# Norms, a row sum and row factors moved to ScalarE, the recurrent residual moved into PSUM

### What does this kernel compute?

```python
def attn0(x):                                  # H = 16 heads of HD = 16
    xn = rms(x, g1)
    Q, K, V = (xn @ W.T).reshape(b, s, 16, 16) # for Wq, Wk, Wv
    Q1, Q2 = split(elu(Q)); K1, K2 = split(elu(K))
    kv1, kv2 = (einsum('bshe,bshd->bsed', K_, V) * SCALE)   # over heads, per position
    attn = einsum(Q1, kv1) - lmb * einsum(Q2, kv2)
    attn = (1 - LAMBDA_INIT) * rms(attn, g2)
    attn = rms(attn, g3) + attn
    return gelu(attn @ W1.T) @ W2.T + attn

def stack(x, ...):                             # once forward, once on the flipped sequence
    h = x
    for i in range(4):
        z, ht = sigmoid(h @ Wz[i].T + bz[i]), tanh(h @ Wh[i].T + bh[i])
        h_new = linear_scan(clip(1 - z), z * ht)
        if i > 0: h_new = h_new + h
        h = layernorm(h_new, gamma, beta)
    return h

x = x + attn0(layernorm(x))
x = x + layernorm(x) @ ternary(weight).T
x = x + concat(stack(fwd), stack(bwd)) @ fusion_W + fusion_b
x = x + gelu(layernorm(x) @ w1 + b1) @ w2 + b2
```

### What does the change do?

The layer norms into xn, n2, n3 and fn are computed on ScalarE as scale and bias; GpSimd makes the bias (minus mean times the inverse root), with two more operations each. The sum of squares of a row is taken by the Square activation itself. The g3 row becomes one factor row on ScalarE, so that VectorE has one product. The lambda factor is put on kv by ScalarE. Keys and values come in lane order out of the projection, so q and k pass elu in one operation. GpSimd's residual addition in M is gone; TensorE transposes the previous state into the same PSUM bank on top. The schedule of pieces stays as it was.

```diff
+            def affine_one(rs, mv, add, neg, step, root, done, s, i):
+                nc.gpsimd.tensor_tensor(rs[:, 1:2], mv[:, 0:1], consts[:, MINUS, 0:1], ALU.mult).then_inc(neg.sem, 1)
+                inv_sqrt(rs[:, 0:1], mv[:, 1:2], 1, add, step, root, s, i)
+                pool.wait_ge(neg.sem, neg.at(s, i))
+                pool.wait_ge(root.sem, root.at(s, i))
+                nc.gpsimd.tensor_tensor(rs[:, 1:2], rs[:, 1:2], rs[:, 0:1], ALU.mult).then_inc(done.sem, 1)
...
-            def m_scan(s, arg):                     # GpSimd
-                if u >= CHAINS:
-                    nc.gpsimd.tensor_tensor(gh[:, u % 2, c], gh[:, u % 2, c], hs[:, u % CHAINS, c], ALU.add)\
-                        .then_inc(M["res"].sem, 1)
...
+            def a_kv(s, j):                         # ScalarE
+                act.wait_ge(A["kvr"].sem, A["kvr"].at(s, 2 * j + 1))
+                nc.scalar.activation(second, second, ACT.Copy, scale=neg_lam[:, 0:1]).then_inc(A["kv"].sem, 1)
...
-                nc.scalar.activation(sq[:, 1], at[:, :], ACT.Square).then_inc(A["sq3"].sem, 1)
+                nc.scalar.activation(sq[:, 1], at[:, :], ACT.Square, accum_out=r3[:, 0:1])\
+                    .then_inc(A["ms3"].sem, 1)
+            def a_rmsc(s, j):                       # ScalarE
+                act.wait_ge(A["r3"].sem, A["r3"].at(s, j))
+                act.wait_ge(A["at2"].sem, A["at2"].at(s, j - 1))
+                nc.scalar.activation(g3f[:, :], g3_row, ACT.Copy, scale=r3[:, 1:2], bias=1.0)\
+                    .then_inc(A["gf"].sem, 1)
+            def a_n2(s, j):                         # ScalarE; xn, n3 and fn alike
+                act.wait_ge(A["rs2"].sem, A["rs2"].at(s, j))
+                act.wait_ge(A["t3"].sem, A["t3"].at(s, j - 1))
+                nc.scalar.activation(n2[:, :], x2[:, j % 2], ACT.Identity, scale=b_rs[:, 0, 0:1],
+                                     bias=b_rs[:, 0, 1:2]).then_inc(A["n2"].sem, 1)
...
-                nc.vector.scalar_tensor_tensor(qe[:, :], em[:, 0:D], 1.0, a0[:, 0:D], ALU.subtract, ALU.max)
-                nc.vector.scalar_tensor_tensor(ke[:, :].rearrange("p (e h) -> p h e", e=HD),
-                                               em[:, D:].rearrange("p (h e) -> p h e", e=HD), 1.0,
-                                               a0[:, D:].rearrange("p (h e) -> p h e", e=HD),
-                                               ALU.subtract, ALU.max).then_inc(A["elu"].sem, 1)
+                nc.vector.scalar_tensor_tensor(qk[:, :], em[:, :], 1.0, a0[:, :], ALU.subtract, ALU.max)\
+                    .then_inc(A["elu"].sem, 1)
...
-            def a_rmsb(s, j):                       # VectorE
-                nc.vector.tensor_reduce(r3[:, 0:1], sq[:, 1], AX_X, ALU.add).then_inc(A["ms3"].sem, 1)
             def a_rmsc(s, j):                       # VectorE
-                dve.wait_ge(A["r3"].sem, A["r3"].at(s, j))
+                dve.wait_ge(A["gf"].sem, A["gf"].at(s, j))
...
-                nc.vector.scalar_tensor_tensor(at2[:, :], g3_row, r3[:, 1:2], at[:, :], ALU.mult, ALU.mult)\
-                    .then_inc(A["u"].sem, 1)
-                dve.wait_ge(A["u"].sem, A["u"].at(s, j))
-                nc.vector.tensor_tensor(at2[:, :], at2[:, :], at[:, :], ALU.add).then_inc(A["at2"].sem, 1)
+                nc.vector.tensor_tensor(at2[:, :], at[:, :], g3f[:, :], ALU.mult).then_inc(A["at2"].sem, 1)
...
             def m_turn(s, u):                       # TensorE
-                    pe.wait_ge(M["res"].sem, M["res"].at(s, C * (u - CHAINS) + C - 1))
+                pe.wait_ge(M["scan"].sem, M["scan"].at(s, C * u + C - 1))
+                terms = (gh[:, u % 2], hs[:, u % CHAINS])[:1 if u < CHAINS else 2]
...
-                            last = nc.tensor.transpose(tu[t][:, (j % 2) * D + c * P:(j % 2) * D + (c + 1) * P],
-                                                       gh[:, u % 2, c, j * P:(j + 1) * P], eye[:, :])
+                            for n, term in enumerate(terms):
+                                last = nc.tensor.matmul(tu[t][:, (j % 2) * D + c * P:(j % 2) * D + (c + 1) * P],
+                                                        term[:, c, j * P:(j + 1) * P], eye[:, :], is_transpose=True,
+                                                        start=n == 0, stop=n == len(terms) - 1)
```

More of the change, by code:

```diff
@@ L235, in build @@
         a_mv = sb("a_mv", NT, 2)
-        a_rs = sb("a_rs", NT)
+        a_rs = sb("a_rs", 2, NT)
         xnT = sb("xnT", C, P)
         em = sb("em", 2 * D)
-        qe = sb("qe", D)
-        ke = sb("ke", D)
+        qk = sb("qk", 2 * D)
         ve = sb("ve", D)
@@ L250, in build @@
         at2 = sb("at2", D)
+        g3f = sb("g3f", D)
         attT = sb("attT", C, P)
@@ L255, in build @@
         b_mv = sb("b_mv", 2, 2)
-        b_rs = sb("b_rs", 2)
+        b_rs = sb("b_rs", 2, 2)
         n2 = sb("n2", D)
@@ L277, in build @@
         f_mv = sb("f_mv", NT, 2)
-        f_rs = sb("f_rs", NT)
+        f_rs = sb("f_rs", 2, NT)
         fnT = sb("fnT", C, T)
@@ L292, in build @@
         A = {n: event("a_" + n, k, e) for n, k, e in (
-            ("bn1", NJ, nc.vector), ("mv1", NJ, nc.vector), ("rs1a", PAIR, nc.gpsimd), ("rs1", PAIR, nc.gpsimd),
-            ("xn", NJ, nc.vector), ("t1", NJ, nc.tensor), ("e1", NJ, nc.scalar), ("qkv", NJ, nc.tensor),
+            ("bn1", NJ, nc.vector), ("mv1", NJ, nc.vector), ("neg1", PAIR, nc.gpsimd),
+            ("rs1a", PAIR, nc.gpsimd), ("rs1b", PAIR, nc.gpsimd), ("rs1", PAIR, nc.gpsimd),
+            ("xn", NJ, nc.scalar), ("t1", NJ, nc.tensor), ("e1", NJ, nc.scalar), ("qkv", NJ, nc.tensor),
@@ L295, in build @@
             ("relu", NJ, nc.scalar), ("v", NJ, nc.scalar), ("exp", NJ, nc.scalar), ("elu", NJ, nc.vector),
-            ("kvp", 2 * NJ, nc.vector), ("kvr", 2 * NJ, nc.vector), ("kv", NJ, nc.vector), ("wp", 2 * NJ, nc.vector),
+            ("kvp", 2 * NJ, nc.vector), ("kvr", 2 * NJ, nc.vector), ("kv", NJ, nc.scalar), ("wp", 2 * NJ, nc.vector),
             ("w", 2 * NJ, nc.vector), ("sq", NJ, nc.scalar), ("ms", NJ, nc.vector), ("r2a", NJ, nc.gpsimd),
-            ("r2", NJ, nc.gpsimd), ("at1", NJ, nc.vector), ("at", NJ, nc.vector), ("sq3", NJ, nc.scalar),
@@ L299, in build @@
[L299 removed]
+            ("r2", NJ, nc.gpsimd), ("at1", NJ, nc.vector), ("at", NJ, nc.vector), ("ms3", NJ, nc.scalar), ("r3a", NJ, nc.gpsimd), ("r3", NJ, nc.gpsimd), ("gf", NJ, nc.scalar),
             ("at2", NJ, nc.vector), ("xa", NJ, nc.gpsimd), ("t2", NJ, nc.tensor), ("e2", NJ, nc.scalar),
             ("w1", NJ, nc.tensor), ("gelu", NJ, nc.scalar), ("w2", NJ, nc.tensor), ("x2", NJ, nc.vector),
[L302 removed]
@@ L303, in build @@
-            ("n2", NJ, nc.vector), ("t3", NJ, nc.tensor), ("e3", NJ, nc.scalar), ("ffn", NJ, nc.tensor),
-            ("x3", NJ, nc.vector), ("bn3", NJ, nc.vector), ("mv3", NJ, nc.vector), ("rs3a", NJ, nc.gpsimd),
-            ("rs3", NJ, nc.gpsimd), ("n3", NJ, nc.vector), ("t4", NJ, nc.tensor),
+            ("bn2", NJ, nc.vector), ("mv2", NJ, nc.vector), ("neg2", NJ, nc.gpsimd), ("rs2a", NJ, nc.gpsimd), ("rs2b", NJ, nc.gpsimd),
+            ("rs2", NJ, nc.gpsimd), ("n2", NJ, nc.scalar), ("t3", NJ, nc.tensor), ("e3", NJ, nc.scalar), ("ffn", NJ, nc.tensor),
@@ L306, in build @@
+            ("x3", NJ, nc.vector), ("bn3", NJ, nc.vector), ("mv3", NJ, nc.vector), ("neg3", NJ, nc.gpsimd), ("rs3a", NJ, nc.gpsimd),
+            ("rs3b", NJ, nc.gpsimd), ("rs3", NJ, nc.gpsimd), ("n3", NJ, nc.scalar), ("t4", NJ, nc.tensor),
             ("e4", NJ, nc.scalar))}
@@ L310, in build @@
             ("a", UC, nc.scalar), ("keep", NJ, nc.gpsimd), ("nb", UC, nc.vector), ("clip", UC, nc.vector), ("scan", UC, nc.vector),
-            ("res", UC - CHAINS * C, nc.gpsimd), ("t", UNITS * 2, nc.tensor), ("bn", UT, nc.vector),
+            ("t", UNITS * 2, nc.tensor), ("bn", UT, nc.vector),
             ("mv", UNITS, nc.vector), ("rsa", UNITS, nc.gpsimd), ("neg", UNITS, nc.gpsimd),
@@ L315, in build @@
         Fv = {n: event("f_" + n, k, e) for n, k, e in (
-            ("bn", NJ, nc.vector), ("mv", NJ, nc.vector), ("rsa", PAIR, nc.gpsimd), ("rs", PAIR, nc.gpsimd),
-            ("n", NJ, nc.vector), ("xb", PAIR, nc.gpsimd), ("t", PAIR * C, nc.tensor), ("e", PAIR * C, nc.scalar),
+            ("bn", NJ, nc.vector), ("mv", NJ, nc.vector), ("neg", PAIR, nc.gpsimd),
+            ("rsa", PAIR, nc.gpsimd), ("rsb", PAIR, nc.gpsimd), ("rs", PAIR, nc.gpsimd), ("n", NJ, nc.scalar), ("xb", PAIR, nc.gpsimd), ("t", PAIR * C, nc.tensor), ("e", PAIR * C, nc.scalar),
             ("g", PAIR * G, nc.tensor), ("hid", PAIR * G, nc.scalar), ("o", NJ, nc.tensor), ("out", NJ, nc.vector))}
@@ L387, in inv_sqrt, with affine_tiles @@
                 nc.gpsimd.tensor_tensor(out_ap, out_ap, neg_half[:, 0:n], ALU.pow).then_inc(done.sem, 1)
+            def affine_tiles(rs, mv, add, neg, step, root, done, s, i):
+                nc.gpsimd.tensor_tensor(rs[:, 1], mv[:, :, 0], consts[:, MINUS, 0:NT], ALU.mult).then_inc(neg.sem, 1)
```

(95 more changed lines are left out.)

6 lines of the change are left out of this document (removed).

### What did one profiled run look like?

The page is one execution under the profiler, slowest core; times in us unless marked ns, Lnnn a source line. Parts: engine busy times, 40 slices in busy tenths (PEclk is TensorE's granted clock), DMA queues, the critical chain, the costliest instruction groups (busy, mean ns, idle before and its releaser), DMA issues.

```text
span 5569.0 us, 59857 instructions
## 1 busy us (share of the span) xinstructions
PE 4516.0 (81%) x16642; PEld 2763.9 (50%) x16642; DVE 5080.9 (91%) x8345; ACT 2811.2 (50%) x4923; POOL 2894.2 (52%) x2852
## 2 busy tenths in 40 slices
PE   2467788888888888888887888888888888888898
PEld 1334454554555445555554555455455545555555
DVE  7999999999999999999999999999999999998552
ACT  1245455555545555455555545555554555545453
POOL 2345555564655646555555555556465564655331
PEclk7678899999999999999999999999999999999999
DMA  1000000000000000000000000000000000000000
GB/s 72 4 4 4 4 8 8 5 8 5 8 9 8 8 5 4 9 8 9 5 9 4 8 9 8 8 5 8 5 8 9 8 8 5 4 8 4 4 4 12
DMA packets 35609, 46.90 MB, mean 8 GB/s; under 512 B 1440, under 2 KB 34336, under 8 KB 34848
## 3 DMA queue, kind: packets, MB, share of 16 engines
q1 hardware_dynamic: 34368, 39.09, 2.1%
q10 hardware_dynamic: 864, 3.35, 0.2%
HBM read 25.66 MB, written 16.78 MB: 8 GB/s over the span
## 4 chain that ended last, share of the span: by engine, by line
DVE 46%; PE 30%; issue 15%; ACT 5%; POOL 4%; DVEq 0%; DMA 0%; ACTq 0%; POOLq 0%; SPq 0%
DVE prod L700 6%; PE pf L892 6%; PE pz L959 6%; DVE m_st L801 5%; PE ph L959 5%; DVE kv L683 5%; PE tu L993 5%; DVE wv L708 4%; DVE prod L675 3%; DVE gh L780 3%; PE tu L983 3%; DVE gh L795 2%; DVE ga L786 2%; PE pf L1011 2%; ACT mn L546 2%
## 5 line engine op out<-in xcount | busy, mean ns | idle before, releaser
L435 POOL TENSOR_TENSOR m_rs<-m_mv,consts 128x4 f32<-128x4 f32 x256 | 267.1, 1043 | 1476.4 <-DVE m_mv L807 1476.4
L428 POOL TENSOR_TENSOR gh<-gh,hs 128x512 f32<-128x512 f32 x384 | 546.7, 1424 | 500.2 <-DVE gh L795 500.2
L959 PE MATMUL pz<-hs,wgru 128*128 128x512 f32 x1536 | 747.2, 610 | 0.0
L959 PE MATMUL ph<-hs,wgru 128*128 128x512 f32 x1536 | 722.6, 593 | 0.0
L546 ACT ACTIVATE mn<-tu,m_rs 128x256 f32<-128x256 f32 x1024 | 494.6, 565 | 447.5 <-POOL m_rs L440 446.8
L531 ACT ACTIVATE ga<-pz,bz_half 128x512 f32<-128x512 f32 x512 | 350.7, 685 | 656.0 <-PE pz L959 656.0
L795 DVE TENSOR_TENSOR_SCAN gh<-ga,gh 128x512 f32<-128x512 f32 x512 | 625.2, 1221 | 8.8
L675 DVE TENSOR_TENSOR prod<-ve,ke 128x2048 f32<-128x2048 f32 x256 | 609.3, 2380 | 3.4
L700 DVE TENSOR_TENSOR prod<-qe,kv 128x2048 f32<-128x2048 f32 x256 | 584.2, 2282 | 0.1
L708 DVE TENSOR_REDUCE wv<-prod 128x128 f32<-128x2048 f32 x256 | 582.9, 2277 | 0.8
L683 DVE TENSOR_REDUCE kv<-prod 128x128 f32<-128x2048 f32 x256 | 582.7, 2276 | 0.9
(11 more groups left out here) (111 smaller groups left out, 8931.2 us busy)
## 6 DMA issues: line engine op xcount, KB each, us to landing
xa<-in_x SPq DMA_DIRECT2D x32, 512.0 KB, 3.9
out_x<-xf SPq DMA_DIRECT2D x32, 512.0 KB, 2.9
wgru<-in_wgru SPq DMA_DIRECT2D x1, 4096.0 KB, 23.3
ff<-in_ff ACTq DMA_DIRECT2D x2, 1024.0 KB, 10.2
w12f<-in_w12f ACTq DMA_DIRECT2D x1, 768.0 KB, 6.4
wqkv<-in_wqkv SPq DMA_DIRECT2D x1, 768.0 KB, 13.6
wfuse<-in_wfuse SPq DMA_DIRECT2D x1, 512.0 KB, 21.4
rows<-in_rows ACTq DMA_DIRECT2D x1, 392.0 KB, 3.0
```

The lines of the kernel that those rows point to most:

```text
L428: nc.gpsimd.tensor_tensor(gh[:, u % 2, c], gh[:, u % 2, c], hs[:, u % CHAINS, c], ALU.add)\
L959: last = nc.tensor.matmul(zh[z][:, :], wgru[:, w, z, i, c * P:(c + 1) * P], src[:, i], start=i == 0, stop=i == C - 1)
```

### How fast was the old version?

| | |
|---|---|
| time, median of 3 | 5573.52 us |
| span of the profiled execution | 5569.0 us |
| VectorE (DVE) busy | 5080.9 us, 91% |
| TensorE (PE) busy | 4516.0 us, 81% |
| GpSimd (POOL) busy | 2894.2 us, 52% |
| ScalarE (ACT) busy | 2811.2 us, 50% |
| chain that ended last | DVE 46%, PE 30%, issue 15%, ACT 5%, POOL 4% |
| DVE norm into xn, L647 | 55.3 us |
| DVE norm into fn, L834 | 43.9 us |
| DVE sum of squares, L732 | 50.7 us |
| DVE g3 factor, L739, and the addition behind it, L742 | 72.4 and 103.0 us |
| DVE elu, L655 and L656 | 52.3 and 73.7 us |
| DVE lambda factor, L691 | 32.5 us |
| POOL residual, L428, 384 times | 546.7 us |
| DVE idle before L780, for ACT | 163.6 us |
| DVE idle before L817, for PE | 145.0 us |
| PE idle before L885, for DVE x L748 and ke L656 | 421.2 and 238.9 us |

### Faster or slower?

Slower: a run takes 8.1% more time than it did.

The changed kernel takes 6022.66 us (6022.24 to 6023.13, four runs) against 5573.53 us: a ratio of 1.0806, 95% interval 1.0791 to 1.0821. It is 449 us slower, outside the range of 5340 to 5650.

What follows compares the result with a forecast made beforehand. The prediction took VectorE to bound the kernel, busy 5080.9 of 5569.0 us. Per period, 43.5 - 3.7 + 5.0 - 2.2 gave 42.6 us, plus 0.4 for TensorE order 43.0: 5510 us, between 5340 and 5650.

Steps and rivals of the forecast that it cites:

- Work taken off VectorE: Norms, row sum, one g3 operation, lambda factor and fused elu leave VectorE: about 470 us, or 3.7 us a period.
- GpSimd's new short operations: On GpSimd, about 640 short operations replace 384 residual additions and cost about the same, 546.7 us.
- The size of the new wait: Before the g3f product, VectorE stands 3.6 to 6.5 us behind ScalarE's tanh and gelu, about 5 us a period.
- less what it waited for elsewhere already: VectorE's idle time before the tanh multiplication (1.3 us) and fused sum (1.1 us) offsets the new wait; 2.2 us subtracted.
- 3.7 us a period for the work taken away: VectorE's removed work, about 470 us, is subtracted from the 43.5 us tile period as 3.7 us.
- the longer TensorE order: TensorE's longer instruction order takes 0.4 us a period off the gain, moving 42.6 to 43.0 us.
- second transposing pass: On TensorE, 1536 more transposes at 0.13 us, 200 us, mostly into idle time.
- The strongest way to the other side: g3f wait paid fully every period, nothing won back: 3.7 us removed, 5 added, about 5735 us; slower by over 0.2%: 0.36.

### Why the forecast of a small gain was wrong

The main cause, outright: the factor row of g3 stands in ScalarE's in-order queue behind two copies, both tanh and, in 56 of the 128 periods, a gelu that waits for TensorE's matmuls. VectorE meets the product with the row first in its half-step and stands there 598 us in all. With this row alone put on ScalarE the old kernel went from 5573 to 6018 us; with the row alone taken back the changed kernel took 5398 us; with the row left on ScalarE but issued ahead of the copies, the tanh and the gelu it took 5371 us. The page "Perfetto Trace Analysis" of the Trainium skill, section "Optimization Strategy", has the reader find the gaps on the engine that is being optimized and what ends them. The traces bear this out for VectorE: the list of its waits names this row first, with 597.6 us.

**Work taken off VectorE: right, a little small.** The forecast was 470 us; 515 us went. The g3 step gave 121 us instead of 72, because the product that is left is also shorter than the addition was (54.4 against 103.0 us). Operations that the change does not touch moved too: the product of wv with the inverse roots fell from 863 to 392 ns, 60 us in all. GpSimd's new short operations had been put at about the 547 us of its additions and cost less: it was busy for 2576 us instead of 2894.

**The size of the new wait: right on average.** It was put at 3.6 us a period, 6.5 with a gelu ahead, 5 on average. The timeline shows 3.96 and 6.88 us at such places, as the 0.50 us of the row itself had been named and then left out of these two figures. The average is 4.7 us (597.6 / 128), over single waits of up to 12.8 us. Issuing the row between tanh and gelu turned a 6.88 us wait into 3.96 us and took 186 us off the whole.

**The first failed step: "less what it waited for elsewhere already".** The forecast took 2.2 us a period off the new wait, because VectorE would no longer stand before the tanh product and the fused sum. In the changed kernel these two waits went from 164 to 188 and from 147 to 127 us: together they grew by 4 us. With the row alone on ScalarE the idle time of VectorE rose by 567 us, which is its new wait alone. The forecast had this part of the change at +286 us (2.8 us a period, less 72 us of work); it measured +444.

**The second failed step, and the larger one: 3.7 us a period for the work taken away.** The forecast subtracted VectorE's removed work from the period almost in full. For all parts but the row that is 347 us (398 us of work, less 51 for the longer TensorE order). They measured 174 us without the waiting row (5571.84 to 5397.87, with 461 us less work) and nothing beside it: 6018 us without them, 6023 with them. The work went, and waits took its place, above all before the recurrent statistics, which the sum did not have: 46 us before, 251 us with the row back on VectorE, 353 us in the changed kernel. So two thirds of the new wait there come from the other parts, and one third from the row. A part of this loss is the second transposing pass, told below. In the changed kernel the waits grew by 7.6 us a period where the forecast had 2.8, and 43.5 - 4.0 + 7.6 gives the measured 47.0.

Even with its wait nearly gone, when the row was issued first, the kernel took 5371 us. The forecast's sum without the wait (43.5 - 3.7 + 0.4 = 40.2 us a period) would be about 5150 us.

**What ties the engines together.** The account of the loop that follows is read from the traces and was not isolated by a run. Before, VectorE was 91% busy and its longest waits were 164 and 145 us. Now it waits in each period for ScalarE, which at the gelu waits for TensorE's matmuls of the same half-step. TensorE in turn waits for the bank that VectorE reads at the head of the next half-step: 706 us, against 421 in the kernel before, 255 with the row back on VectorE and 832 with the row alone. VectorE's standing is thus handed on to TensorE, whose next work comes late. Work that VectorE no longer has before it meets such a wait only makes the wait longer. The row is not all of this: TensorE has 51% of the chain in the changed kernel, but also 50% with the row back on VectorE.

**TensorE's clock fell as well.** Behind the matmuls that end at about 3031 us TensorE waits 6.8 us for VectorE, until 3038 us, and the granted clock of the changed kernel is then at the lower of its two levels (0.50, 1.2 GHz). These are windows of its trace: us, busy time and instruction count by engine (TensorE, its weight loads, VectorE, ScalarE, GpSimd), the clock, DMA share and GB/s.

```profile
3031.00:3034.00 3.00, 0.43 (x1) 0.00 (x0) 3.00 (x4) 0.36 (x2) 3.00 (x1) 0.99 0.00 0
3034.00:3038.00 4.00, 0.00 (x0) 0.00 (x0) 3.83 (x15) 1.71 (x4) 2.29 (x4) 0.50 0.00 0
3038.00:3040.00 2.00, 1.75 (x4) 1.16 (x5) 1.80 (x7) 1.71 (x4) 1.72 (x6) 0.50 0.00 0
3040.00:3042.00 2.00, 2.00 (x3) 0.57 (x2) 2.00 (x2) 0.49 (x2) 2.00 (x2) 0.50 0.00 0
3042.00:3044.00 2.00, 2.00 (x10) 1.89 (x9) 2.00 (x2) 1.46 (x2) 1.24 (x3) 0.50 0.00 0
3044.00:3046.00 2.00, 2.00 (x6) 0.92 (x5) 1.97 (x3) 0.87 (x2) 0.00 (x0) 0.96 0.00 0
```

The four matmuls of 1.88 us took 3.62 us there, and the eight back transposes of 1.09 us took 1.92:

```profile
3038.70 3.62 PE L1014 MATMUL pf<-fnT,ff 128*128 128x512 f32 x4
3042.11 1.92 PE L986 MATMUL tu<-eye,mn 128*128 128x128 f32 x8
```

With the row issued first, the same place of the period has the higher level (2.4 GHz), with 0.8 us of TensorE idle in the window where it waits:

```profile
3022.00:3024.00 2.00, 1.22 (x3) 0.19 (x1) 1.83 (x6) 0.97 (x3) 1.92 (x3) 1.00 0.00 0
3024.00:3026.00 2.00, 1.55 (x6) 0.85 (x6) 1.80 (x7) 1.97 (x5) 1.63 (x7) 1.00 0.00 0
```

Over the whole run the same 18178 matmuls keep TensorE busy for 4771 us with the row in the wrong place and for 4579 us with the row first, at mean clocks of 0.895 and 0.952. How much of these 192 us lies on the chain was not measured by itself. The Trainium skill, page "TensorE: Matmul & The Clock Gate", section "HAM oscillation — how this bites in real kernels", tells of matmul bursts that start cold each time because of the wait between them, there for a DMA; the trace agrees at this place, where the wait is for VectorE, with 0.50 behind the 6.8 us wait.

**The second transposing pass: its price was too small.** The forecast had 200 us of TensorE, mostly in idle time, and 0.4 us a period on the end, 51 us. The 200 us were right: TensorE was busy for 4771 us with the pass and 4577 us without it. Taking it back in the changed kernel, with the additions on GpSimd again, gained 98 us, and the wait before the statistics fell from 353 to 174 us. That is a net figure, as VectorE's work grew by 149 us at the same time. So beside the waiting row the pass costs 98 us and all the remaining parts gain 93 (6018 to 5925 us), which together is the 5 us between 6018 and 6023. Whether the pass gains or loses against the GpSimd addition when the row is issued first was not tried.

**The strongest way to the other side named the right wait and was still too mild.** It had the wait paid in full with nothing won back, 5735 us. The wait was 4.7 us a period and not over its 5. What it still had wrong is the 3.7 us for the removed work, which did not come off.

### What carries over to other kernels?

Before an operation is moved to an engine with idle time, look at what stands ahead of it in that engine's order, and at what those instructions wait for: 0.50 us of work on an engine that was 50% busy cost 444 us, and issuing it some instructions earlier gave 652 us back. Count such a new wait in full, and subtract nothing for waits elsewhere unless a row shows that they end in the same event. Do not count work taken off the busiest engine as time either, once that engine waits for the others in each period: 461 us less work on VectorE gave 174 us without the waiting row and, together with the second transposing pass, nothing beside it. A long wait on an engine proves nothing by itself: ScalarE's 751 us before the lambda factor could be taken away with no gain (6034 us), as they only moved to its next instructions.

### What did the runs show of the hardware that I had not expected?

GpSimd's additions slow VectorE where the two run at the same time. With the 384 residual additions of 128x512 put back on GpSimd in the changed kernel, VectorE's same 7321 instructions took 4715.0 us instead of 4565.6. The tanh product went from 690 to 832 ns, as these two lines show, the first of the changed kernel and the second with the additions on GpSimd:

```profile
L791 DVE SCALAR_TENSOR_TENSOR gh<-ga,gh 128x512 f32<-128x512 f32 x512 | 353.2, 690 | 187.9 <-ACT ga L576 187.9
```

```profile
L799 DVE SCALAR_TENSOR_TENSOR gh<-ga,gh 128x512 f32<-128x512 f32 x512 | 426.0, 832 | 141.3 <-ACT ga L584 141.3
```

In the second kernel the 132 of these products that overlap one of the additions take 1238 ns on average, and the other 380 take 691, as all 512 do in the changed kernel. The page "GPSIMD Engine Reference" of the Trainium skill, section "Key points", says that the two share their paths to SBUF and collide where VectorE reads two inputs from there; the trace agrees for these two-input operations, by 142 ns on average over all 512.

The sum of squares on ScalarE costs one short instruction more behind each Square: 128 of them at 197 ns, 25.2 us in all.

```profile
L518 ACT ACTIVATION_READ_ACCUMULATOR sq<-at 128x1 f32 x128 | 25.2, 197 | 0.0
```
